# Full attention's tables prepared during the second norm, and the second experts' weights loaded during the last batch

## The edit

The spreading tables, the cleared buffers and the copy of the first batch's tokens are made by GpSimd in the second norm's block; the load of `spread` moves to the loads that the norm issues first. The second experts' two large weights are loaded by SyncE during full attention, into the memory of `xnT` and `xn_all`, once the last batch's tokens are copied and the last scatter is done. In banded attention the reciprocal comes ahead of `normalise` on VectorE.

```diff
 # layer_norm, gpsimd
+            if prepare:
+                spread, xnb, spread_hi, spread_lo, vaug, placed = prepare
+                pool.wait_ge(first_loaded, 16 * len(first))
+                for kind in range(2):
+                    for copy in range(3):
+                        ...
+                            nc.gpsimd.tensor_scalar(to, cols, float(on), None, ALU.mult)
+                    ...
+                        nc.gpsimd.tensor_scalar(to, cols, 0.0, None, ALU.mult)
+                nc.gpsimd.memset(vaug[:, :, :, HD1:], 0.0).then_inc(v_zeroed, 1)
+                nc.gpsimd.memset(placed[:], 0.0).then_inc(v_zeroed, 1)
+                pool.wait_ge(v_zeroed, 2)
+                nc.gpsimd.memset(vaug[:, :, :, HD1:HD1 + 1], 1.0).then_inc(v_zeroed, 1)
+                pool.wait_ge(xnT_ready, S // CH)
+                nc.gpsimd.tensor_copy(xnb[:], xnT[:, 0:S])
 # banded_attention, vector
-                    for stage, m in ((normalise, s - 3), (invert, s - 2), (mask_scores, s), (add_out, s - 4), (keep_turned, s - 1)):
+                    for stage, m in ((invert, s - 2), (normalise, s - 3), (mask_scores, s), (add_out, s - 4), (keep_turned, s - 1)):
 # full_attention
+        @block.sync
+        def _(sp):
+            sp.wait_ge(xnb_ready, ONE + B - 1)
+            sp.wait_ge(scatter.sent, B * scatter.each)
+            for dst, src in ahead:
+                sp.dma_start(dst, src).then_inc(ahead_loaded, 16)
 # full_attention, gpsimd: the tables and memsets are gone from the start of the block
             def begin(ring, line):
                 take_all(ring, first_units())
                 take_all(line, first_line())
-                copy_tokens(ring, 0, 0)
 # full_attention, tensor: one copy less to count, no wait for the tables
-                pe.wait_ge(xnb_ready, ONE + b + ahead + 1)
+                pe.wait_ge(xnb_ready, ONE + b + ahead)
...
-                pe.wait_ge(spread_ready, ONE + 16)
 # build
-                   pairs(["router1", "bo1"]), rest=pairs(["qkv1", "wo1", "bias1", "cos1", "sin1", "spread", "strip"]),
+                   pairs(["router1", "bo1", "spread"]), rest=pairs(["qkv1", "wo1", "bias1", "cos1", "sin1", "strip"]), prepare=(t["spread"],) + prepared,
...
+        t["up1"], t["down1"] = xnT[:].rearrange("p (e f) -> p e f", f=F), xn_all[:]
+        ahead = pairs(["up1", "down1"])
...
-        outer2 = part(["up1", "bup1", "down1", "bdown1"])
+        outer2 = part(["bup1", "bdown1"])
         experts(nc, "e1_", STEPS1, rows_in[1], flat(rows_out[1]), T - 1, plans[1]["expert"], t["up1"], None, t["down1"], t["bup1"], t["bdown1"], ones,
-                t["ident"], sb, ps, sem, alone, pairs(["up1", "bup1", "down1", "bdown1"]))
+                t["ident"], sb, ps, sem, alone, pairs(["bup1", "bdown1"]), (ahead_loaded[1], len(ahead)))
```

More of the change, by code:

```diff
@@ L20 @@
 CAP = int(1.25 * T / E)
+SH = P // GH
 LAG = 3
@@ L73, in layer_norm @@
 def layer_norm(nc, name, x, xn, xnT, logits, router_w, skip_bias, ident, part, sb, ps, sem, first=(), x_dram=None, rest=(),
-               zero=(), plan=None, rows=None, values_out=None, split=None):
+               zero=(), plan=None, rows=None, values_out=None, split=None, prepare=None):
     NC, TC = T // CH, CH // P
@@ L94, in layer_norm @@
     bias_out, skip_ready = sem(name + "bias_out"), sem(name + "skip_ready")
+    v_zeroed = sem(name + "v_zeroed") if prepare else None
     if split:
@@ L133, in _ @@
                 nc.gpsimd.memset(zeros[:, D:D + 1].bitcast(U32), NOWHERE).then_inc(zero_ready, 1)
+            if prepare:
[3 more added lines that the diff above has]
+                    for copy in range(3):
+                        cols = spread[:, kind].rearrange("p g (i r) -> p g i r", r=SH)[:, :, :, copy * HD1:(copy + 1) * HD1]
+                        low = (copy == 1) if kind == 0 else (copy == 2)
+                        for dst, on in ((spread_hi, not low), (spread_lo, low)):
+                            to = dst[:, kind].rearrange("p g (i r) -> p g i r", r=SH)[:, :, :, copy * HD1:(copy + 1) * HD1]
+                            nc.gpsimd.tensor_scalar(to, cols, float(on), None, ALU.mult)
+                    for dst in (spread_hi, spread_lo):
+                        to = dst[:, kind].rearrange("p g (i r) -> p g i r", r=SH)[:, :, :, 3 * HD1:]
+                        cols = spread[:, kind].rearrange("p g (i r) -> p g i r", r=SH)[:, :, :, 3 * HD1:]
+                        nc.gpsimd.tensor_scalar(to, cols, 0.0, None, ALU.mult)
[5 more added lines that the diff above has]
+                nc.gpsimd.tensor_copy(xnb[:], xnT[:, 0:S])
             for g in range(G if split else 0):
@@ L745, in __init__ @@
         self.nc, self.xn_all, self.plan, self.rows, self.last, self.tiles, self.alone, self.top = nc, xn_all, plan, rows, last, tiles, alone, top
+        self.each = 16 * tiles * top
         self.xn, self.index, self.slots = sb(name + "xn", [P, top, tiles, RW]), sb(name + "index", [P, top, tiles], U32), slots
@@ L939, in _, with full_attention @@
                     nc.vector.tensor_scalar(y[:, j, :], ps[:, 6 + j, 0:D], tag[:, j, 1:2].bitcast(F32), None, ALU.mult).then_inc(y_kept, 1)
-def full_attention(nc, x, xnT, w, biases, cos, sin, spread, strip, wo, ident, scatter, sb, ps, sem, alone):
+def full_attention(nc, x, xnT, ahead, ahead_loaded, prepared, w, biases, cos, sin, spread, strip, wo, ident, scatter, sb, ps, sem, alone):
     sem, start = count_from_one(nc, sem)
-    QT, SH = TB, P // GH
+    QT = TB
     NQC = S // CH
     NSTEP, NSCORE = NQC * TB, NQC * TB * GH
-    xnb = sb("a1_xnb", [P, S])
+    xnb, spread_hi, spread_lo, vaug, placed = prepared
     rope = sb("a1_rope", [P, 2, 2, CH])
     hi, lo = sb("a1_hi", [P, 2, S], F32R), sb("a1_lo", [P, 2, S], F32R)
-    spread_hi, spread_lo = sb("a1_spread_hi", [P, 2, G, P], F32R), sb("a1_spread_lo", [P, 2, G, P], F32R)
     qs, qm = (sb("a1_" + n, [P, 2, S], F32R) for n in ("qs", "qm"))
     ks, padded = sb("a1_ks", [P, 2, S], F32R), sb("a1_padded", [P, G, 2, S], F32R)
-    vaug = sb("a1_vaug", [P, TB, NH, SH])
     halfmax, negmax = sb("a1_halfmax", [P, 2, QT, GH, NQC]), sb("a1_negmax", [P, QT, GH])
-    placed = sb("a1_placed", [P, QT, P])
     NPB = 8
@@ L970, in full_attention @@
                                                        sem("a1_split_ready"))
-    v_zeroed, spread_ready = sem("a1_v_zeroed"), sem("a1_spread_ready")
     max_joined, padded_ready = sem("a1_max_joined"), sem("a1_padded_ready")
@@ L1301, in _ @@
         def _(dve):
-            dve.wait_ge(v_zeroed, ONE + 3)
             def rotate(ring, line, b, banks, ahead, kind, c):
@@ L1404, in begin @@
             def begin(ring, line):
-                act.wait_ge(v_zeroed, ONE + 3)
                 take_all(ring, first_units())
@@ L1464, in build @@
         qkv_parts = nc.dram_tensor("qkv_parts", [G, P, 2, QKV], F32).ap()
-        passed, ahead_loaded = sem("passed"), sem("ahead_loaded")
+        passed, ahead_loaded = sem("passed"), [sem(f"ahead_loaded{n}") for n in range(2)]
         def alone(engine):
@@ L1502, in build @@
         ahead = pairs(weights0) + [(t["down0"], src["down0"])]
-        banded_attention(nc, x, xnT, qkv_parts, ahead, ahead_loaded, t["wo0"], t["bias0"], t["cos0"], t["sin0"], t["mask"], t["ident"],
+        banded_attention(nc, x, xnT, qkv_parts, ahead, ahead_loaded[0], t["wo0"], t["bias0"], t["cos0"], t["sin0"], t["mask"], t["ident"],
                          scatter, sb, ps, sem, alone)
@@ L1507, in build @@
         experts(nc, "e0_", STEPS0, rows_in[0], flat(rows_out[0]), 2 * T - 1, plans[0]["expert"], t["gate0"], t["up0"], t["down0"], None, None, None,
-                t["ident"], sb, ps, sem, alone, ahead=(ahead_loaded, len(ahead)))
+                t["ident"], sb, ps, sem, alone, ahead=(ahead_loaded[0], len(ahead)))
         held.close()
@@ L1512, in build @@
         outer1 = part(["router1", "bo1", "qkv1", "wo1", "bias1", "cos1", "sin1", "spread", "strip"])
+        prepared = (sb("a1_xnb", [P, S]), sb("a1_spread_hi", [P, 2, G, P], F32R), sb("a1_spread_lo", [P, 2, G, P], F32R),
+                    sb("a1_vaug", [P, TB, NH, SH]), sb("a1_placed", [P, TB, P]))
         layer1 = held
@@ L1521, in build @@
         scatter = Scatter(nc, "s1_", xn_all, plans[1], flat(rows_in[1]), E * CAP - 1, NT // B, slot_of, sb, sem, alone)
-        full_attention(nc, x, xnT, t["qkv1"], t["bias1"], t["cos1"], t["sin1"], t["spread"], t["strip"], t["wo1"],
+        t["up1"], t["down1"] = xnT[:].rearrange("p (e f) -> p e f", f=F), xn_all[:]
+        ahead = pairs(["up1", "down1"])
+        full_attention(nc, x, xnT, ahead, ahead_loaded[1], prepared, t["qkv1"], t["bias1"], t["cos1"], t["sin1"], t["spread"], t["strip"], t["wo1"],
                        t["ident"], scatter, sb, ps, sem, alone)
```

## What the kernel has to compute

```python
xn = _layernorm(x, axis=-1)
x = x + _L1_attn_ref(xn, ...) + _L1_ffn_ref(xn, ...)

# _L1_attn_ref: 16 heads of 8, every token attends to all 1024 of its sequence
q = _rope(proj(Wq, bq)); k = _rope(proj(Wk, bk)); v = proj(Wv, bv)
scores = jnp.einsum('bhqd,bhkd->bhqk', q, k) / jnp.sqrt(HEAD_DIM)
attn = jax.nn.softmax(scores, axis=-1)
out = jnp.einsum('bhqk,bhkd->bhqd', attn, v) ... @ Wo + bo

# _L1_ffn_ref: each token goes to one of 8 experts, at most 640 tokens to an expert
h = jax.nn.relu(jnp.einsum('ecm,emf->ecf', dispatched, w1) + b1[:, None, :])
expert_out = jnp.einsum('ecf,efm->ecm', h, w2) + b2[:, None, :]
```

## Baseline

| | value |
|---|---|
| time, median of 3 runs | 2273.85 us (2272.22 to 2273.88) |
| the profiled execution: time | 2273.95 us |
| the profiled execution: span | 2272.2 us |
| mean granted TensorE clock | 0.931 of full speed |
| busy: TensorE / VectorE / ScalarE / GpSimd | 87% / 65% / 56% / 29% |
| norm and routing of the second layer, 1100 to 1171 us: TensorE / VectorE / GpSimd busy | 23.23 / 49.01 / 0.31 us |
| 1171 to 1186 us: TensorE / GpSimd busy | 0.00 / 12.63 us |
| full attention from 1186 to 2040 us: TensorE busy, DMA | 792.04 us, 4 GB/s |
| 2092 to 2112 us: TensorE busy, DMA | 2.66 us, 228 GB/s |

### One profiled run, no edit

The page is one execution under the profiler, slowest core; times in us unless marked ns, Lnnn a source line. Parts: engine busy times, 40 slices in busy tenths (PEclk is TensorE's granted clock), DMA queues, the critical chain, the costliest instruction groups (busy, mean ns, idle before and its releaser), DMA issues. The chain is left out here.

```text
span 2272.2 us, 47120 instructions
## 1 busy us (share of the span) xinstructions
PE 1981.4 (87%) x14064; PEld 1264.8 (56%) x14065; DVE 1480.7 (65%) x3375; ACT 1266.8 (56%) x3071; POOL 668.9 (29%) x661
## 2 busy tenths in 40 slices
PE   4399999999999989999436999999999999997794
PEld 4288788788888876666322433433343334332573
DVE  5577767777767763333547887877877787871343
ACT  1166666665666654444101676766777677776342
POOL 2254435444454422333125113122212311300232
PEclk6699999999999999999656899999999999999897
DMA  9110011101011301111520000000000000000213
GB/s 278 47 57 31 30 31 48 38 30 31 30 48 38 140 12 34 40 41 40 149 53 10 1 1 1 1 12 1 1 1 12 1 1 1 11 1 17 90 39 93
DMA packets 73125, 87.54 MB, mean 39 GB/s; under 512 B 8847, under 2 KB 60952, under 8 KB 72146
## 3 DMA queue, kind: packets, MB, share of 16 engines
q1 hardware_dynamic: 65938, 72.05, 10.9%
q0 software_dynamic: 6976, 12.84, 1.7%
HBM read 54.61 MB, written 31.68 MB: 38 GB/s over the span
## 5 line engine op out<-in xcount | busy, mean ns | idle before, releaser
L1422 ACT ACTIVATE a_probT<-ps 128x512 f32<-128x512 f32 x1024 | 544.9, 600 | 257.2 <-PE ps L1256 256.2
L1316 DVE TENSOR_REDUCE a_halfmax<-ps 128x2 f32<-128x1024 f32 x512 | 601.4, 1220 | 119.8 <-PE ps L1203 116.2
L1256 PE MATMUL ps<-a_qm,a_padded 64*128 64x512 f32 x1024 | 363.2, 446 | 9.2 <-ACT a_probT L1422 6.8
L1256 PEld LDWEIGHTS ps<-a_qm,a_padded 64*128 64x128 f32 x1024 | 161.5, 187 | 304.8 <-ACT a_probT L1422 271.3
L561 ACT ACTIVATE a_prob<-a_masked,a_negmax 128x256 f32<-128x256 f32 (+1 forms) x512 | 249.4, 489 | 141.2 <-DVE a_negmax L495 139.2
L1203 PE MATMUL ps<-a_padded,a_qs 64*128 64x512 f32 x1024 | 285.7, 477 | 46.0 <-DVE a_halfmax L1316 23.8
L1266 PE MATMUL ps<-a_probT,a_vaug 128*32 128x512 f32 x2048 | 275.4, 610 | 0.7 <-ACT a_probT L1422 0.7
L338 POOL TENSOR_TENSOR a_qk<-a_rope 128x512 f32<-128x512 f32 x128 | 163.0, 1286 | 293.3 <-DVE a_rope L478 285.2
L1143 POOL TENSOR_SCALAR a_padded<-a_ks,strip 128x512 fp32r<-128x512 f32 x64 | 99.4, 1565 | 495.4 <-ACT a_ks L1377 495.4
L382 PE MATMUL ps<-a_xn_hi,a_w_qk 128*128 128x512 f32 x512 | 199.5, 432 | 31.3 <-DMA a_w_qk<-qkv_parts 20.6
L844 POOL DMA_INDIRECT rows_out<-e_y,e_tag x120 | 116.8, 973 | 285.1 <-DMA rows_out<-e_y,e_tag 153.3
(11 more groups left out here) (196 smaller groups left out, 3508.2 us busy)
## 6 DMA issues: line engine op xcount, KB each, us to landing
a_w_qk<-qkv_parts SPq DMA_DIRECT2D x16, 1024.0 KB, 5.3
e_xt<-rows_in SPq DMA_DIRECT2D x120, 65.0 KB, 1.8
rows_in<-n_zeros SPq DMA_DIRECT2D x1, 4940.0 KB, 36.7
a_w_v<-qkv_parts SPq DMA_DIRECT2D x16, 256.0 KB, 3.1
up<-in_up SPq DMA_DIRECT2D x2, 2048.0 KB, 14.3
n_got<-rows_out SPq DMA_DIRECT2D x16, 256.0 KB, 5.4
rows_in<-n_zeros SPq DMA_DIRECT2D x1, 2860.0 KB, 21.0
n_w_raw<-in_qkv SPq DMA_DIRECT2D x1, 2560.0 KB, 9.2
```

The lines of the kernel that those rows point to most:

```text
L1256: nc.tensor.matmul(line_bank(n), padded[rows, k % G, HEADS[i] % 2, kt * P:(kt + 1) * P], qm[rows, k % 2, qc * CH:(qc + 1) * CH], start=Tru ...
L1316: nc.vector.tensor_reduce(halfmax[:, k % 2, t, pair::2, c], banks, AX.X, ALU.max, negate=True).then_inc(dve_free, 1)
L1422: nc.scalar.activation(probT[:, u % NPB, :], line_bank(n), ACT.Exp, scale=HD1 ** -0.5).then_inc(line_free, 1)
```

## A guess before measuring

TensorE was taken to be busy almost throughout, waiting where the change acts. The terms summed as 2273.85 - 12.8 - 12.1 - 1 - 2 + 2.5 = 2248.5 us, with a range of 2242 to 2256.

## On the chip

The edit saved 0.9% of the run time.

The changed kernel takes 2253.2 us (median of 4 runs, 2252.65 to 2253.84) where the kernel before took 2273.22 us (median of 4, one run more than in the table above): 20.0 us less, a ratio of 0.991 with a 95% interval of 0.9894 to 0.9926. The spans of the profiled executions are 2252.0 and 2272.2 us.

What follows compares the result with a forecast made beforehand.

Steps and rivals of the forecast that it cites:

- Start of full attention: At full attention's start, TensorE would start about where GpSimd did before, as its preparation moves into the norm: 12.8 us less.
- Start of the second experts: With 4 MB of weights loaded during the last batch, the first transpose would come at 2101.3, not 2113.40: 12.1 us less.
- One microsecond more from a clock that recovers sooner: In the second experts, a shorter idle stretch should let TensorE's granted clock recover sooner: 1 us less.
- The swap of the reciprocal and the product on VectorE in banded attention: In banded attention, reciprocal ahead of product would save about a tenth of a microsecond where it binds, 2 us altogether.
- The price in the norm: In the second norm, 2 us for a later first addition and 0.5 us for GpSimd working beside VectorE.
- The feared slowdown: 4 MB delaying instruction fetches in full attention 16 us, GpSimd traffic stretching norm and routing 12: 2276.5 us; slower 0.01.

## Review

### Why the prediction came out right in the total and missed in its small terms

The forecast was 2248.5 us within 2242 to 2256, and 2253.2 us were measured, 20.0 less than before. The main cause of the gain is what was forecast: two seams in which TensorE stood idle for work that could be done earlier gave 24.2 us in the trace, and the norm, beside which GpSimd now works, took 4.7 back.

- **Start of full attention, said to be worth 12.8 us: right.** It was 13.08 us in the trace: from the copy of the logits to full attention's first matmul 30.92 us before and 17.84 after. The first matmul had waited for GpSimd's copy of the first tokens, at the end of a string of 20 GpSimd instructions; now it waits for nothing but the block to start. With this preparation alone put back at the start of full attention the stretch was 30.9 us again and the kernel took 2264.7 us.
- **Start of the second experts, said to be worth 12.1 us.** It was 11.16: from the block's first load to the first transpose 15.61 us before and 4.45 after. TensorE had waited for 4 MB of weights. With the weights alone loaded late again the kernel took 2264.5 us, 11.3 more than the changed one. The estimate put the first transpose 1.0 us after the start of the last clearing (2101.3 against 2100.28); it came 1.95 after it, and 2.2 in the first experts of the kernel before, where this could have been read.
- **One microsecond more from a clock that recovers sooner: missed.** The idle stretch ahead of the first transpose fell from 18.3 to 7.2 us, and TensorE's granted clock was at half of full speed (1.2 GHz) when the work began, as before the change. It rose to 2.4 GHz about 3 us after the first transpose in both, so the shorter idle stretch brought no sooner recovery. First to second transpose took 4.41 us before and 4.20 after, 0.2 us. In two of the other measured kernels with the same short stretch the clock stayed at half for about 9 us, and their experts took 146.3 and 146.4 us instead of 143.4.
- **The swap of the reciprocal and the product on VectorE in banded attention, said to be worth 2 us: missed.** With the old order put back alone the kernel took 2253.06 us, and TensorE was not busy for 40.1 us of banded attention, against 40.6 with the new order. TensorE waited 17 times and 11.0 us for the reciprocal and now waits 17 times and 11.1 us for the product. The prediction saw that both were needed, and still charged the wait's end to their order.
- **The price in the norm, said to be 2.5 us (2 for later first rows, 0.5 for GpSimd beside VectorE): the largest miss, 4.66 us in the profiled execution.** Of it, the later first rows were sized well, 1.5 us in this execution; from the norm's first load to its first addition the four kernels that load the table first took 6.3, 6.4, 7.3 and 8.1 us, and the two that don't 4.8 and 4.9, on average 2.2 more. The half microsecond for GpSimd beside VectorE was the step that failed: 3.14 us were lost, nearly all in one 0.17 us instruction of VectorE that took 3.04 us because two GpSimd memsets were under way. With the memsets moved ahead of VectorE's first rows the norm was 2.9 us shorter and the kernel took 2251.4 us.
- **The feared slowdown didn't come.** It had the 4 MB hold up full attention by 16 us and GpSimd's traffic stretch norm and routing by 12. Full attention took 910.3 us after and 911.6 before, and the norm lost 3.1 us, nearly all in one instruction and not as a stretch of them all.

In sum, the terms of the prediction made a gain of 25.4 us, and the two spans differ by 20.2. The 5.2 us between them are the norm's 2.2, the swap's 2.0, the experts' start with 0.9 and the clock with 0.8 (1 forecast, 0.2 seen), less 0.3 that full attention's start gave beyond its term, and less 0.4 in stretches that differ by more than that between kernels whose code there is the same; those 0.4 aren't assigned to anything.

### What to carry to other kernels

If the first instruction of a block on the busiest engine waits for another engine's long string of preparation, moving the string ahead can be worth its whole length, here 13 us. The inputs must exist earlier, and the preparing engine must be idle there. The wait is read from the releaser in the engine's first row of the block. To size what is left after such a move, look for a stage of the same kernel that already starts without the wait. Large loads for the next stage go behind the last use of buffers in the current one, where the DMA queues are empty.

Before a helper engine is put beside a stage that is one long chain on VectorE, look at which of its instructions are long: a short VectorE instruction can wait for the whole of a long GpSimd one, and for the next. Put the long ones where VectorE is idle anyway. And where an engine needed two results that VectorE makes in turn, exchanging their order won nothing here: the wait then ended with the other of the two.

### What the runs showed of the hardware that was not expected

- A VectorE addition of 128x4 elements took 3.04 us instead of 0.17, across two GpSimd memsets of 2.65 and 0.95 us; its aggregation beside the same memset kept its 0.38 us for four. In the kernel with the weights loaded late the same addition, coming 0.2 us before the end of the first memset, took 0.24 us. GpSimd's own products, 0.52 us alone, took 0.72 to 1.00 us beside VectorE's additions of two tensors.
- After the same 7 us of idleness TensorE's granted clock rose from 1.2 to 2.4 GHz about 3 and 4 us after the first transpose in two of the four kernels with the weights ahead, and about 9 us after it in the other two, which made a stage of 143.4 us about 3 us longer. After 18 us of idleness, in the kernel before and in the one with the weights loaded late, it took about 3 and 4 us too. So the length of the pause didn't set the recovery here. Kernels with the same code in this stage differ by 3 us in it, and a change of 2 us can't be read from the total alone.
- Moving 4 MB at 178 GB/s on average, over 24 us of full attention, left TensorE 97% busy at a granted clock of 1.00.
